# Second graph layer: four gathered tiles per block, and two spill tiles shared by eight blocks

## The edit

Each block gathers its first four tiles (512 positions). What a block has beyond 512 is shared: eight blocks share two spill tiles, 256 positions, and each block has a stretch of them that begins at `shift`. Which source rows stand in a spill tile is found by products of 0/1 matrices (`move`) with the two 8-bit halves of the indices of the fifth tile, on TensorE. The mask of a block becomes 512 + 256 positions wide, so that a block is added up from six tiles, four of its own and two shared. The arena is laid out anew, the TensorE loop is written out, and the flag is set if eight blocks need more than 256 spill positions.

```diff
@@ -41,6 +41,9 @@
 SLOTS = 16
 BPW = 3
 TILES = 5
+MAIN = 4
+OCT = 8
+SPILL = 2
 def gnn_program(nc, x, adj, weight, bias, node_w, edge_w, W1, out):
@@ -478,6 +481,7 @@
+        SPILL_AT = 24000
         adu, o = arena(0, 2, UNITS, UW)
         abf, o = arena(o, UNITS, UW, dt=BF16)
         gat, o = arena(o, 2 * GT, D)
@@ -1166,8 +1170,6 @@
                     d.drain().then_inc(bf.front.var, 1)
             staged(d, body, 1)
             d.drain()
-            then(d, d.tensor_reduce(badc[:, 0:1], bad[:, :], AX, ALU.max))
-            d.drain().then_inc(L["flag1"], 1)
         o = mx_end
@@ -1357,15 +1359,33 @@
         assert nom_end <= WORK
-        gt2, o = arena(nom_end, 2 * GT, DYP)
-        gt2 = gt2.rearrange("p (k n) d -> p k n d", k=2)
-        otf, o = arena(o, 2 * TILES, P)
+        MW, SW = MAIN * P, SPILL * P
+        CW = MW + SW
+        gtm, o = arena(nom_end, OCT * MAIN, DYP)
+        gtm = gtm.rearrange("p (k q) d -> p k q d", k=OCT)
+        gts, o = arena(o, 2 * SPILL, DYP)
+        gts = gts.rearrange("p (k q) d -> p k q d", k=2)
+        otf, o = arena(o, 2 * (MAIN + SPILL), P)
         otf = otf.rearrange("p (k q) n -> p k q n", k=2)
-        iow2, o = arena(o, EW, dt=F16)
+        iow2, o = arena(o, MW, dt=F16)
         idb2, o = arena(o, P, dt=BF16)
-        mm2, o = arena(o, 2, EW, dt=BF16)
-        mm1, o = arena(o, EW, dt=BF16)
+        mm2, o = arena(o, 2, CW, dt=BF16)
+        mm1, o = arena(o, CW, dt=BF16)
+        assert o <= SPILL_AT, o
+        nva, o = arena(SPILL_AT, NB)
+        total, o = arena(o, NB)
+        over, o = arena(o, NB)
+        shift, o = arena(o, NB)
+        place, o = arena(o, NB)
+        spill_first, o = arena(o, NB)
+        spill_last, o = arena(o, NB)
+        part, o = arena(o, 2, NB)
+        parts, o = arena(o, NB, 2, dt=BF16)
+        found, o = arena(o, OCT)
+        spill_idx, o = arena(o, OCT)
+        move, o = arena(o, NB, SW, dt=BF16)
         assert o <= WORK, o
+        spill_ix = spill_idx.bitcast(I32)
         F = {n: sem("fm_" + n) for n in (
             "const",
             "m",
@@ -1378,21 +1398,100 @@
             "o",
             "o_pool",
             "out")}
-        F["gat"] = [[sem(f"fm_gat{k}{b}") for b in range(GB)] for k in range(2)]
+        F["main"] = [sem(f"fm_main{k}") for k in range(OCT)]
+        F["spill"] = [sem(f"fm_spill{k}") for k in range(2)]
+        X = {n: sem("sx_" + n) for n in ("counts", "total", "places", "move_dve", "move_pool", "found", "idx")}
+
+        def spill_counts(d):
+
+            d.tensor_tensor(nva, last_e[:, :], first_e[:, :], ALU.subtract)
+            d.drain().then_inc(X["counts"], 1)
+
+        def spill_totals(p):
+
+            p.wait_ge(X["counts"], 1)
+            p.partition_all_reduce(total, nva, P, RADD)
+            p.drain().then_inc(X["total"], 1)
+
+        def spill_places(d):
+
+            by_oct = lambda v: v.rearrange("p (o b) -> p o b", b=OCT)
+            d.wait_ge(X["total"], 1)
+            d.memset(shift, 0.0)
+            then(d, d.tensor_scalar(over, total, float(MW), 0.0, ALU.subtract, ALU.max))
+            for b in range(1, OCT):
+                then(d, d.tensor_tensor(by_oct(shift)[:, :, b], by_oct(shift)[:, :, b - 1],
+                                        by_oct(over)[:, :, b - 1], ALU.add))
+            d.tensor_tensor(place, shift, over, ALU.add)
+            d.tensor_scalar(spill_first, first_e[:, :], float(MW), float(MW), ALU.max, ALU.subtract)
+            d.tensor_scalar(spill_last, last_e[:, :], float(MW), float(MW), ALU.max, ALU.subtract)
+            d.drain()
+            then(d, d.scalar_tensor_tensor(bad[:, :], place, float(SW), bad[:, :], ALU.is_gt, ALU.max))
+            d.tensor_tensor(spill_first, spill_first, shift, ALU.add)
+            d.tensor_tensor(spill_last, spill_last, shift, ALU.add)
+            d.tensor_reduce(badc[:, 0:1], bad[:, :], AX, ALU.max)
+            d.tensor_scalar(place, shift, posc[:, 0:1], 1.0, ALU.add, ALU.add)
+            d.tensor_scalar(over, over, posc[:, 0:1], None, ALU.is_gt)
+            d.drain().then_inc(L["flag1"], 1)
+            then(d, d.tensor_tensor(place, place, over, ALU.mult))
+            d.tensor_scalar(place, place, 1.0, None, ALU.subtract)
+            fifth = idx[:, :].rearrange("p (n q) -> p n q", q=TILES)[:, :, TILES - 1]
+            d.tensor_scalar(part[:, 0, :].bitcast(I32), fifth, 8, None, ALU.logical_shift_right)
+            d.tensor_scalar(part[:, 1, :].bitcast(I32), fifth, KEY - 1, None, ALU.bitwise_and)
+            d.drain().then_inc(X["places"], 1)
+            for v in range(2):
+                d.tensor_copy(parts[:, :, v], part[:, v, :].bitcast(I32))
+
+        def spill_moves(v, blocks):
+
+            for n in blocks:
+                v.tensor_scalar(move[:, n, :], iow[:, 0:SW], place[:, n:n + 1], None, ALU.is_equal)
+
+        def spill_pe(t):
+
+            t.wait_ge(X["move_dve"], 1)
+            t.wait_ge(X["move_pool"], 1)
+            for o in range(NB // OCT):
+                for q in range(SPILL):
+                    for b in range(OCT):
+                        n = o * OCT + b
+                        last = t.matmul(bank[7][:, (o * SPILL + q) * 2:(o * SPILL + q) * 2 + 2],
+                                        move[:, n, q * P:(q + 1) * P], parts[:, n, :],
+                                        start=(b == 0), stop=(b == OCT - 1))
+            last.then_inc(X["found"], 1)
+
+        def spill_indices(d):
+
+            got = bank[7][:, 0:2 * OCT].rearrange("p (n v) -> p n v", v=2)
+            d.wait_ge(X["found"], 1)
+            then(d, d.tensor_copy(found, got[:, :, 1]))
+            then(d, d.scalar_tensor_tensor(found, got[:, :, 0], float(KEY), found, ALU.mult, ALU.add))
+            d.tensor_copy(spill_ix, found)
+            d.drain().then_inc(X["idx"], 1)
         def fm_pool(p):
-            p.iota(iow2, pattern=[[1, EW]], base=0, channel_multiplier=0, allow_small_or_imprecise_dtypes=True)
+            p.iota(iow2, pattern=[[1, MW]], base=0, channel_multiplier=0, allow_small_or_imprecise_dtypes=True)
             p.tensor_copy(idb2, ident[:, :])
             p.drain().then_inc(F["const"], 1)
             p.wait_ge(bf.tyo, 16 * NG)
-            for n in range(NB * TILES):
-                b, k = n // TILES, n // GT % 2
-                if n % TILES == 0:
-                    p.wait_ge(F["nom"], b + 1)
-                    p.sem_inc(s_go, 1)
-                p.indirect_dma_start(gt2[:, k, n % GT, :], None, table_y,
-                                     bass.IndirectOffsetOnAxis(idx[:, n:n + 1], 0)) \
-                    .then_inc(F["gat"][k][b % GB], 16)
+            p.wait_ge(X["idx"], 1)
+            for n in range(NB):
+                o = n // OCT
+                if n % OCT == 0:
+                    if o >= 2:
+                        p.wait_ge(F["nom"], OCT * o)
+                        p.sem_inc(s_go, 1)
+                    for q in range(SPILL):
+                        m = o * SPILL + q
+                        p.indirect_dma_start(gts[:, o % 2, q, :], None, table_y,
+                                             bass.IndirectOffsetOnAxis(spill_ix[:, m:m + 1], 0)) \
+                            .then_inc(F["spill"][o % 2], 16)
+                p.wait_ge(F["nom"], n + 1)
+                p.sem_inc(s_go, 1)
+                for q in range(MAIN):
+                    p.indirect_dma_start(gtm[:, n % OCT, q, :], None, table_y,
+                                         bass.IndirectOffsetOnAxis(idx[:, n * TILES + q:n * TILES + q + 1], 0)) \
+                        .then_inc(F["main"][n % OCT], 16)
         FIRST, THEN, LAST = slice(0, 20), slice(20, 28), slice(28, NB)
         AT_FIRST, AT_THEN, AT_OUT = 21, 29, 25
@@ -1403,8 +1502,11 @@
             def mask(n):
                 d.wait_ge(F["t"], n + 1)
-                then(d, d.tensor_scalar(mm1, iow2, last_e[:, n:n + 1], None, ALU.is_lt))
-                d.scalar_tensor_tensor(mm2[:, n % 2, :], iow2, first_e[:, n:n + 1], mm1, ALU.is_ge, ALU.mult)
+                d.tensor_scalar(mm1[:, 0:MW], iow2, last_e[:, n:n + 1], None, ALU.is_lt)
+                then(d, d.tensor_scalar(mm1[:, MW:CW], iow2[:, 0:SW], spill_last[:, n:n + 1], None, ALU.is_lt))
+                d.scalar_tensor_tensor(mm2[:, n % 2, 0:MW], iow2, first_e[:, n:n + 1], mm1[:, 0:MW], ALU.is_ge, ALU.mult)
+                d.scalar_tensor_tensor(mm2[:, n % 2, MW:CW], iow2[:, 0:SW], spill_first[:, n:n + 1], mm1[:, MW:CW],
+                                       ALU.is_ge, ALU.mult)
                 d.drain().then_inc(F["m"], 1)
             def measured(n):
@@ -1462,23 +1564,26 @@
             t.sem_inc(F["t"], 2)
             t.sem_inc(F["nom"], 2 * GB)
             t.wait_ge(F["const"], 1)
-            with t.Fori(0, NG // 2) as j:
-                for k in (0, 1):
-                    g = 2 * j + k
-                    for b in range(GB):
-                        t.wait_ge(F["m"], GB * g + b + 3)
```

(56 more changed lines are left out.)

## The program it belongs to

```python
def mobius_matvec(W, x):
    x_norm = _norm(x)
    mx = x @ W
    mx_norm = _norm(mx)
    res = _tan_k(mx_norm / x_norm * _artan_k(x_norm)) * (mx / mx_norm)
    return jnp.where(mx_norm <= EPS, 0.0, res)

def weighted_midpoint_lincomb(A, X):
    gamma = jnp.maximum(2.0 / (1.0 + KAPPA * jnp.sum(X * X, axis=-1, keepdims=True)), 1e-15)
    denom = _clamp_abs(A @ (gamma - 1.0))
    nom = A @ (gamma * X)
    ...

h = jnp.maximum(_layernorm(x, axis=-1), 0.0)
x = x + _L0_gnn_ref(h, adj, L0_gnn_weight, L0_gnn_bias, L0_gnn_node_w, L0_gnn_edge_w)
h = jnp.maximum(_layernorm(x, axis=-1), 0.0)
x = x + _L1_gnn_ref(h, adj, L1_gnn_W)     # mobius_matvec, midpoint, relu, expmap0
```

## The kernel as it stood

| what | value |
|---|---|
| time, median of three | 753.71 us |
| the profiled execution's own time | 754.82 us |
| its span | 753.2 us |
| PE, DVE, ACT, POOL busy | 67%, 61%, 46%, 53% |
| mean granted TensorE clock | 0.815 |
| POOL on the chain that ended last | 16% (L1393 alone) |
| mean granted clock from 580 to 640 us | 0.74 |

### One profiled run, no edit

How to read it: one execution, slowest core, us unless ns; L and a number is a source line. 1 busy time by engine, 2 the same in 40 slices (tenths; PEclk the granted TensorE clock), 3 DMA queues, 4 the chain that set the end, 5 groups by cost and what they waited for, 6 DMA issues and landing times.

```text
span 753.2 us, 12364 instructions
## 1 busy us (share of the span) xinstructions
PE 502.6 (67%) x3644; PEld 419.0 (56%) x3644; DVE 458.2 (61%) x1862; ACT 348.2 (46%) x718; POOL 402.6 (53%) x465
## 2 busy tenths in 40 slices
PE   3688454758796787879688789860665666576460
PEld 2467333557685776768577688750444445454340
DVE  3476768787877578787896577463333232465544
ACT  3587564566555356655323654771111111234444
POOL 4144446475754546565657300044777777777751
PEclk9899765969799798989897979995778777758765
DMA  8954669878868487786323200035444433445731
GB/s 308 378 195 173 223 245 350 315 274 291 291 231 297 170 323 257 264 303 216 83 72 98 64 1 1 0 115 159 102 108 106 106 99 99 100 105 156 184 91 58
DMA packets 39308, 132.04 MB, mean 175 GB/s; under 512 B 6608, under 2 KB 23888, under 8 KB 35152
## 3 DMA queue, kind: packets, MB, share of 16 engines
q1 hardware_dynamic: 22736, 84.87, 30.4%
q0 software_dynamic: 16512, 46.49, 23.0%
HBM read 118.69 MB, written 12.65 MB: 174 GB/s over the span
## 4 chain that ended last, share of the span: by engine, by line
PE 23%; DVE 18%; POOL 16%; issue 14%; DMA 10%; ACT 9%; DVEq 5%; SPq 2%; POOLq 1%; ACTq 1%
POOL work L1393 16%; PE bank L819 8%; DMA work<-in_adj 7%; ACT work L615 4%; PE bank L1479 3%; PE bank L1658 3%; PE bank L758 2%; PE bank L249 2%; DVEq L1208 2%; PE bank L790 2%; DMA table_h<-front 2%; DVE work L1095 2%; DVE fs L1051 1%; DVE front L1019 1%; SPq L1732 1%
## 5 line engine op out<-in xcount | busy, mean ns | idle before, releaser
L713 POOL DMA_INDIRECT work<-table_h,work x160 | 162.6, 1016 | 100.8 <-issue 73.1
L1393 POOL DMA_INDIRECT work<-table_y,idx x160 | 159.1, 995 | 59.1 <-issue 59.1
L1479 PE MATMUL bank<-work 128*128 128x257 f32 x320 | 117.3, 536 | 90.1 <-issue 49.1
L615 ACT ACTIVATE work<-work 128x2048 bf16<-128x2048 f32 x64 | 121.8, 1903 | 55.6 <-PE bank L758 26.0
L1479 PEld LDWEIGHTS bank<-work 128*128 128x128 f32 x320 | 83.4, 271 | 112.7 <-issue 51.8
L819 PE MATMUL bank<-work 128*128 128x128 f32 x640 | 99.4, 320 | 14.8 <-DVEq L1097 14.8
L819 PEld LDWEIGHTS bank<-work 128*128 128x128 f32 x640 | 93.1, 231 | 16.8 <-DVEq L1097 14.4
L1355 DVE SCALAR_TENSOR_TENSOR fs<-work 128x256 f32<-128x256 f32 x32 | 13.7, 428 | 125.5 <-ACTq L1507 125.4
L758 PE MATMUL bank<-work 128*128 128x256 bf16 x512 | 71.8, 292 | 17.8 <-ACT work L615 17.8
L1506 ACT ACTIVATE work<-bank 128x257 f32<-128x257 f32 x32 | 12.3, 384 | 140.1 <-PE bank L1479 140.1
L758 PEld LDWEIGHTS bank<-work 128*128 128x128 bf16 x512 | 51.3, 104 | 33.6 <-ACT work L615 23.6
(11 more groups left out here) (240 smaller groups left out, 928.5 us busy)
## 6 DMA issues: line engine op xcount, KB each, us to landing
work<-in_adj SPq DMA_DIRECT2D x32, 2048.0 KB
table_y<-work SPq DMA_DIRECT2D x8, 520.0 KB, 4.2
gx<-in_x SPq DMA_DIRECT2D x8, 512.0 KB, 8.5
table_h<-front SPq DMA_DIRECT2D x8, 512.0 KB, 4.6
front<-in_x POOLq DMA_DIRECT2D x8, 512.0 KB, 5.2
out<-gx SPq DMA_DIRECT2D x8, 512.0 KB, 3.3
work<-table_h,work POOLq DMA_INDIRECT x160, 4.8
work<-table_y,idx POOLq DMA_INDIRECT x160, 2.9
```

Source lines behind the costliest of these rows:

```text
L615: a.activation(abf[:, h, :], adu[:, b % 2, h, :], ACT.Copy, accum_out=cnt[:, k, b, h:h + 1]).then_inc(L["conv"], 1)
L713: p.indirect_dma_start(gat[:, k, n, :], None, table_h, bass.IndirectOffsetOnAxis(ix[:, k, n:n + 1], 0)) \
L1393: p.indirect_dma_start(gt2[:, k, n % GT, :], None, table_y, bass.IndirectOffsetOnAxis(idx[:, n:n + 1], 0)) \
L1479: last = t.matmul(bank[4 + b % 2][:, 0:DY], otf[:, b % 2, q, :], gt2[:, k, b * TILES + q, 0:DY], start=(q == 0), stop=(q == TILES - 1))
```

## Expected

The prediction took GpSimd's chain of indirect DMA gathers in the second layer to set the pace: 753.7 - 31 (24 gathers fewer) + 3 (later first gather) + 5 (blocks over the feed's pace) = 731 us, range 722 to 744.

## Timing with the edit

The edit saved 2.5% of the run time.

The changed kernel takes 736.87 us, the median of 10 runs (733.04 to 739.90), against 754.95 us for the kernel before beside it (10 runs, 752.03 to 760.26). The ratio is 0.975, with a 95% interval of 0.9718 to 0.9781: 18 us less. The profiled execution took 735.16 us, with a span of 733.4 us and a mean granted TensorE clock of 0.860 (0.815 before).

A forecast was written before the change was run, and what follows sets the result against it.

The forecast's parts named there:

- 24 gathers fewer on GpSimd's chain of issues: Second layer's gathers: GpSimd's back-to-back indirect DMAs set the pace, so 136 issues instead of 160 take 31 us off.
- the mean of before, 1.30 us for each: Second layer's gathers: 160 in 207.6 us give 1.30 us each, used to price the 24 dropped at 31 us.
- 3 us for a later first gather: Before the first gather: 128 small products for spill indices, 11 to 19 us against about 13, start it 3 us later.
- fall mostly into waits: Spill index preparation: the work of DVE and GpSimd for it mostly falls into waits on TensorE; no size of its own.
- 5 us for blocks over the pace of the feed: TensorE and ScalarE loop: six tiles make 4.5 to 6.1 us a block against 5.5 of feed; 5 us allowed.
- the 2.9 to 4.5 forecast: TensorE in each block: six tiles instead of five make its matmuls take 2.9 to 4.5 us.
- the tail stays as it is: Behind the last gather: the tail of about 28 us stays.
- The way to a slower end: TensorE held at 1.2 GHz throughout: twelve matmuls 5.8 us, a block 7.3 us, near 775 us; 0.04 chance of slower overall.
- the two allowances of 8 us together: Terms added back: 3 us for the first gather starting later, 5 us for blocks slower than their feed.

## Looking back

### Why the prediction was right, and where it was not

The prediction was 731 us, 722 to 744, and the kernel takes 736.87 us; the change is 18 us where 23 were forecast.

**The main cause: 24 gathers fewer on GpSimd's chain of issues.** This step held. The 160 gathers of the second layer took 207.6 us in the kernel before; the 136 of the changed one took 179.2, 179.8 and 177.4 us in three traces, 28.8 us less on average against 31 forecast. It holds in isolation too. The kernel before with nothing but 24 gathers left out took 730.38 us against 757.00 us beside it, 26.6 us less. The changed kernel with 24 and 52 gathers put back into buffers that nothing reads took 760.30 and 794.48 us against 733.38 us beside them, 26.9 and 61.1 us more, and a first run with 24 put back took 756.40 us. With the 24 back the changed kernel is as slow as the kernel before (0.998 and 1.003 of it), so the whole gain hangs on the number of issues. An issue of 1.25 to 1.32 us on this chain is worth 1.0 to 1.2 us of the stretch from the first gather to the end, by the traces; the times, taken over all runs, give 0.8 to 1.2 us.

**The sum of the gathers was taken with the mean of before, 1.30 us for each.** In the changed kernel it is 1.30 to 1.32 us, and 1.27 us where the kernel before merely leaves 24 out. The spacing is 1.25 us where nothing disturbs, so 24 issues fewer are 30.0 us by themselves. An issue beside VectorE's masks takes up to 1.41 us instead of 0.95. With masks made for two blocks only, the same 136 gathers took 171.7 us, so the masks of the changed kernel cost 7.1 us of its gathers (178.8 - 171.7). Most of that was in the price already, because the kernel before has masks too. An issue with no VectorE instruction beside it lasts 0.947 us on average. Above that the issues of the kernel before lasted 7.3 us in all, those of the changed kernel 9.2, 9.4 and 7.4 us, 1.4 us more on average: 30.0 - 1.4 gives the 28.8 us measured to 0.2 us. The prediction, which counted issues alone, had nothing for these 1.4 us. The change makes four mask instructions per block where there were two, but their number alone does not set the loss: with its 24 gathers left out the kernel before, its masks as they were, lost only 3.0 us. Had the changed kernel lost no more than that, its gathers would have been 5.7 us shorter; which order of the masks would bring this wasn't tried. The Trainium skill, "SBUF — State Buffer", section "SBUF: two separate sides", says that a DMA issued from GpSimd gets no descriptors while VectorE holds the ports the two share. The traces agree in kind, with up to 1.41 against 0.95 us beside the masks, never more than 0.96 us with no VectorE instruction beside, and 13 spacings over 1.28 us against 35 to 44 once the masks are gone; a fivefold lengthening, as the page tells of one transfer, is not seen here. Which of the four mask instructions does it, and whether it holds those ports, wasn't tried.

**3 us for a later first gather: about right in size, wrong in its reason.** The stretch from the end of the first layer to the first gather grew from 57.0 us (56.0 with 24 gathers left out) to 58.4 to 59.0 us, and fell to 56.6 us with the preparation of the spill indices left out: about 2 us. The prediction had put it on small products of TensorE, 128 of them in 11 to 19 us, priced by a transpose of 128 columns. There are 64 (4 groups x 2 tiles x 8 blocks), and they take 1.74 us, as this row of the changed kernel's TensorE timeline has it:

```profile
510.50 1.74 PE L1458 MATMUL bank<-work 128*128 128x2 bf16 x64
```

The loss is on VectorE, whose work was said to fall mostly into waits. Its eight 0/1 matrices stood ahead of a copy that TensorE waited for, as the timelines of VectorE and then of TensorE show:

```profile
494.98 2.27 DVE L1448 TENSOR_SCALAR work<-work 128x256 bf16<-128x256 f16 x8
497.44 1.29 DVE L313 COPY front<-bank 128x512 f32<-128x512 f32 x2 [0.18 <-issue]
```

```profile
498.81 1.09 PE L302 MATMUL bank<-ident,work 128*128 128x128 f32 x8 [0.82 <-DVEq L314]
502.33 3.69 PE L1763 MATMUL bank<-w,front 128*128 128x256 f32 x16 [2.42 <-ACTq L1727]
```

In the kernel before the same two steps were:

```profile
492.79 1.04 PE L299 MATMUL bank<-ident,work 128*128 128x128 f32 x8
495.14 3.69 PE L1658 MATMUL bank<-w,front 128*128 128x256 f32 x16 [1.32 <-ACTq L1622]
```

The transposes waited 0.82 us for that copy where they had not waited, and the next products 2.42 us for ScalarE where they had waited 1.32: 1.9 us together. With the preparation left out both waits are as in the kernel before. So this is the 2 us.

**5 us for blocks over the pace of the feed, because six tiles take longer than five: not in the steady stretch, and at the end for another reason.** Up to about block 20 a block's result is copied mostly 4 to 6 us behind its last issue, so the six tiles keep up. TensorE was granted 0.91 of full speed from 580 to 640 us, against 0.74 before, and its twelve matmuls took 3.1 us in one block and 4.4 us in the next, within the 2.9 to 4.5 forecast. In the last blocks, with the row-wise mathematics of the others on ScalarE and VectorE between the products, they fall behind: block 31 is copied 9.0 to 12.0 us after its last issue, against 8.1 us before. Behind the last gather stand 29.1 to 32.0 us instead of 28.1, about 2 us. The claim that the tail stays as it is was wrong by that. In the kernel before with 24 gathers left out it even grew to 33.8 us, and with 52 put back it shrank to 24.6 us: the shorter the feed, the longer the end. The six tiles are not its cause: with the two spill tiles neither transposed nor multiplied the end was 29.1 us as well, and the kernel before with 24 gathers left out, five tiles and a shorter feed, had the longest.

**The way to a slower end, TensorE held at 1.2 GHz throughout and 775 us, didn't occur.** From 580 to 640 us the granted clock was 0.91, 0.82 and 0.97 of full speed in the three traces of the changed kernel.

**The sum.** From the traces, the three changed ones on average against the one before: the gathers 178.8 - 207.6 = -28.8, the stretch ahead of them 58.7 - 57.0 = 1.7, the end 30.2 - 28.1 = 2.1, together -25.0 us. The forecast's terms said -31 + 3 + 5 = -23. The medians say -18 (three ratios: 0.975, 0.979, 0.970, so 16 to 23 us). Part of the difference is that the profile before was of an execution whose first layer ended at 460.5 us, while in the three traces of the changed kernel it ended at 463.1 to 465.6 us, 3.8 us later on average. A variant of the kernel before, with the same first layer, had 465.6 us, so this is not shown to come from the change. Most of the other 3 us is the choice of executions: the three profiled ones of the changed kernel took 1.7, 2.1 and 3.5 us less than the medians of their runs, the one before 0.1 us less. What makes a median execution of the changed kernel that much longer than the profiled one no trace shows. So the main term held, and the errors of the terms partly cancelled, which is luck: the gathers brought 2.2 us less than forecast (28.8 for 31), the two allowances of 8 us together were twice what their stretches cost (3.8 us), one of them for a wrong reason. The later first layer and the gap between profiled and median executions stood in no term, and they make the total 5 us smaller than forecast.

### What to carry to other kernels

Where one engine issues indirect DMAs back to back, count its issues and price them by the undisturbed spacing (1.25 us here), then look at what stands beside them: VectorE's masks cost the 136 gathers 7.1 us here, while the kernel before with 24 gathers fewer lost only 3.0 us to all VectorE work. Look at the end as well: when the feed of a loop becomes faster, work of other engines in its last turns can take over, and 2 to 6 us came back there. Price an added piece of work by the wait that it makes on the path, not by its size: 64 added products took 1.74 us where the first gather was waiting for the table anyway, and eight small matrices ahead of a copy cost 2 us. And before sizes of a few us are read from two profiles, compare a stretch that neither kernel changes; here it differed by 5 us on its own.

### What had not been expected of the hardware

- A gather issued by GpSimd took 0.95 us, never more than 0.96 us with no VectorE instruction beside it, and up to 1.41 us beside VectorE's masks (bf16 out of f16 and bf16 in SBUF), with 0.30 us between issues in either case.
- 64 bf16 products of 128x128 by two columns took 1.74 us, 27 ns each, with different weights for each.
- The granted TensorE clock of the steady stretch (580 to 640 us) was 0.74 in the kernel before and 0.91, 0.82 and 0.97 in three executions of the changed kernel, with six tiles for a block and a shorter period. With the shorter period alone, 24 gathers left out of the kernel before, it was 0.86. It was 0.72 in the changed kernel with the two spill tiles not multiplied, and that run was none the slower for it (730.87 us).
- Executions of one program ended the first layer at times that lie 2.5 us apart (463.1, 464.2, 465.6), and those of one source with other second layers up to 5.4 us (462.3 to 467.7).
